# Local attention on eight cores: the probability-value products of two pairs of heads together in every second step

### What does this kernel compute?

```python
sim = jnp.einsum('bhwid,bhwjd->bhwij', bq, bk)
mask = (i < j) | (i > j + WINDOW) | (j == -1)
sim = jnp.where(mask, -jnp.finfo(sim.dtype).max, sim)
attn = jax.nn.softmax(sim, axis=-1)
out = jnp.einsum('bhwij,bhwjd->bhwid', attn, bv)
...
o = o.transpose(0, 2, 1, 3).reshape(b, n, INNER)
x = x + o @ wo
```

### What was edited?

At s = 3 TensorE and VectorE no longer handle the value product of pair 0. At s = 4 they handle pairs 0 and 1, and at s = 6 pairs 2 and 3. On TensorE these products now stand ahead of the transposes of the step, where they stood behind them. The wait for `V` and `V2` moves with the first product from s = 3 to s = 4. No operation is added or dropped.

```diff
@@ -567,13 +567,14 @@
 
                 if s < FP and s % 2 == 0:
                     f_scores(l, b, s // 2)
+                if s == 4:
+                    pe.wait_ge(S["f_v", b], (l + 1) * 2)
+                    pe.wait_ge(S["f_v2", b], (l + 1) * 2 * 16)
+                if 4 <= s and s % 2 == 0:
+                    f_pv(l, b, s - 4)
+                    f_pv(l, b, s - 3)
                 if 2 <= s < FP + 2:
                     f_transposes(l, b, s - 2)
-                if s == 3:
-                    pe.wait_ge(S["f_v", b], (l + 1) * 2)
-                    pe.wait_ge(S["f_v2", b], (l + 1) * 2 * 16)
-                if 3 <= s:
-                    f_pv(l, b, s - 3)
 
             def f_wo(l, b):
 
@@ -1326,12 +1327,13 @@
                 if 1 <= s < FP + 1:
                     dve.wait_ge(S["f_exp", b], k)
                     dve.reciprocal(pair_rows(frs, b, s - 1), pair_rows(fsum, b, s - 1)).then_inc(S["f_rsum", b], 1)
-                if 3 <= s:
-                    dve.wait_ge(*bank_filled(("f_o", l, b, s - 3)))
-                    t, free = bank_to_read(("f_o", l, b, s - 3))
-                    dve.tensor_copy(OT[:, b, s - 3, :], t[:, 0:SEQ]).then_inc(S["f_oT", b], 1)
-                    dve.wait_ge(S["f_oT", b], k - 2)
-                    dve.sem_inc(free, 1)
+                if 4 <= s and s % 2 == 0:
+                    for i in (s - 4, s - 3):
+                        dve.wait_ge(*bank_filled(("f_o", l, b, i)))
+                        t, free = bank_to_read(("f_o", l, b, i))
+                        dve.tensor_copy(OT[:, b, i, :], t[:, 0:SEQ]).then_inc(S["f_oT", b], 1)
+                        dve.wait_ge(S["f_oT", b], l * FP + i + 1)
+                        dve.sem_inc(free, 1)
 
             def f_wo(l, b):
```

### What does the profiler show before the change?

One profiled execution on the slowest core, in us unless ns is written; L12 is line 12 of the kernel. 1 busy time (PEld: TensorE's weight loads), 2 busy tenths in 40 slices (PEclk: granted clock), 3 DMA queues, 4 the chain that ended last, 5 costly groups with the idle time before them and its releaser, 6 DMA issues.

```text
span 207.6 us, 4168 instructions; the slowest of 8 cores (205.1 to 207.6 us)
## 1 busy us (share of the span) xinstructions
PE 188.1 (91%) x1392; PEld 118.7 (57%) x1392; DVE 145.7 (70%) x406; ACT 128.1 (62%) x294; POOL 60.7 (29%) x70
## 2 busy tenths in 40 slices
PE   6999999995899999999999978999998999987871
PEld 2685555664577756755645666856784444353440
DVE  2693987785357886889766755554667279889992
ACT  2248254578281396775559979465766584974681
POOL 2029330034160000314442254600000004768920
PEclk9999999998899999999999999999999999999999
DMA  6854249990000000212422000000000000000001
GB/s 139 260 218 149 101 97 262 302 293 18 3 0 3 5 0 3 101 51 105 129 75 53 5 3 0 3 2 3 0 2 0 0 0 0 5 0 0 0 2 51
DMA packets 5156, 12.66 MB, mean 61 GB/s; under 512 B 880, under 2 KB 1424, under 8 KB 4880
## 3 DMA queue, kind: packets, MB, share of 16 engines
q1 hardware_dynamic: 5136, 12.41, 19.7%
HBM read 6.87 MB, written 0.26 MB: 34 GB/s over the span
## 4 chain that ended last, share of the span: by engine, by line
PE 66%; DVE 19%; issue 7%; ACT 4%; POOL 2%; DVEq 0%; ACTq 0%; POOLq 0%
PE banks L527 6%; PE banks L614 4%; PE banks L512 4%; PE banks L428 4%; PE banks L447 4%; PE banks L587 4%; PE banks L706 3%; PE banks L807 3%; PE banks L691 3%; DVE MS L1318 3%; PE banks L544 3%; PE banks L667 3%; PE banks L469 3%; DVE heads L1606 2%; PE banks L470 2%
## 5 line engine op out<-in xcount | busy, mean ns | idle before, releaser
L1663 POOL TENSOR_TENSOR QK<-QK,swapped 128x512 f32<-128x512 f32 x16 | 20.3, 1271 | 56.0 <-DMA swapped<-sines 55.9
L1017 ACT ACTIVATE MS<-MS,fnm 128x128 f32<-128x128 f32 x64 | 24.8, 390 | 4.7 <-DVE fnm L1318 3.5
L1689 POOL TENSOR_TENSOR MS<-MS,frs 128x512 f32<-128x512 f32 x16 | 16.5, 1039 | 38.0 <-DVE frs L1328 38.0
L1318 DVE CUSTOM_DVE_ANT_0 MS<-banks,W,qn 128x128 f32<-128x128 f32 x64 | 18.5, 348 | 11.0 <-PE banks L527 9.8
L979 ACT ACTIVATE squares<-banks 128x512 f32<-128x512 f32 x16 | 9.6, 597 | 18.6 <-DVE sines L1285 18.6
L1414 DVE TENSOR_REDUCE nmax<-banks 128x4 f32<-128x1024 f32 x16 | 18.8, 1218 | 1.6 <-PE banks L667 1.3
L1090 ACT ACTIVATE PT<-banks 128x1024 f32<-128x1024 f32 x16 | 15.5, 1018 | 5.1 <-PE banks L691 4.5
L1028 ACT ACTIVATE PP<-banks 128x512 f32<-128x512 f32 x16 | 9.4, 588 | 11.2 <-PE banks L544 10.7
L447 PE MATMUL banks<-W 128*128 128x256 f32 x48 | 14.4, 424 | 0.6 <-DVE W L1234 0.6
L1284 DVE TENSOR_TENSOR QK<-banks,rope 128x512 f32<-128x512 f32 x16 | 11.0, 688 | 5.3 <-PE banks L470 4.3
L1699 POOL TENSOR_TENSOR QK<-W,dt 128x512 f32<-128x512 f32 x3 | 3.1, 1048 | 39.2 <-ACT dt L1137 39.2
(11 more groups left out here) (221 smaller groups left out, 421.5 us busy)
## 6 DMA issues: line engine op xcount, KB each, us to landing
swapped<-sines SPq DMA_DIRECT2D x32, 128.0 KB, 2.1
W<-w SPq DMA_DIRECT2D x1, 1562.0 KB, 18.6
W<-w SPq DMA_DIRECT2D x1, 1561.5 KB, 12.1
V<-V SPq DMA_DIRECT2D x8, 128.0 KB, 7.9
W<-w SPq DMA_DIRECT2D x1, 793.5 KB, 7.0
W<-w SPq DMA_DIRECT2D x1, 642.5 KB, 9.8
W<-w SPq DMA_DIRECT2D x1, 544.0 KB, 8.7
W<-w SPq DMA_DIRECT2D x2, 256.0 KB, 5.5
```

The lines of the kernel that those rows point to most:

```text
L1017: m = A(P, P, ACT.Exp, scale=-1.0, bias=pair_rows(fnm, b, s)[:, i:i + 1], accum_out=pair_rows(fsum, b, s)[:, i:i + 1])
L1318: dve.tensor_tensor_reduce(pair(MS, b, s)[:, c], t[:, a:a + 128], wt("band")[:, i % 2 * 128:i % 2 * 128 + 128], qn[:, 2 * b + i % 2, h:h + ...
L1663: gp.tensor_tensor(QK[:, p, :, tokens(b)], QK[:, p, :, tokens(b)], swapped[:, b, k % NSIN, :, :], ALU.add)\
L1689: gp.tensor_tensor(P, P, pair_rows(frs, b, s - 1).unsqueeze(2).to_broadcast([128, 4, 128]), ALU.mult)\
```

### How fast was the old version?

| what | value |
|---|---|
| time, median of 3 executions | 209.81 us (208.89 to 209.82) |
| profiled execution: span of its slowest core (core 6) | 207.6 us |
| spans of the eight cores in it | 205.1 to 207.6 us |
| TensorE matmuls busy | 188.1 us, 91% |
| VectorE busy | 145.7 us, 70% |
| ScalarE busy | 128.1 us, 62% |
| GpSimd busy | 60.7 us, 29% |
| share of the chain of waits on TensorE, VectorE, issue | 66%, 19%, 7% |

### Faster or slower?

The kernel now needs 1.3% less time.

| | before | after |
|---|---|---|
| time, median of 4 executions | 209.38 us (208.89 to 209.82) | 206.58 us (206.06 to 206.80) |
| ratio | | 0.9873, 95% interval 0.984 to 0.9906 |
| spans of the eight cores in the profiled execution | 205.1 to 207.6 us | 203.6 to 204.2 us |
| TensorE matmuls busy, slowest core | 188.1 us | 186.4 us |
| VectorE, ScalarE, GpSimd busy | 145.7, 128.1, 60.7 us | 145.3, 128.4, 60.6 us |

The profiled execution of the changed kernel took 206.06 us at a span of 204.2 us, and it is the shortest of the four. The kernel is 2.80 us faster. Between the two profiled executions the longest span of a core fell by 3.4 us and the shortest by 1.5 us, and the eight spans lie within 0.6 us of each other instead of 2.5 us; in the other three executions of the change they lie within 1.1 to 1.4 us.

A forecast was written before the change was run, and what follows sets the result against it. The prediction took TensorE to bound the kernel around both attentions. From 209.8 us it took off 2.6 + 0.5 - 0.3 = 2.8 us and predicted 206.9 us, with a range of 204.8 to 209.4.

The forecast's parts named there:

- The hole: Layer 0, first value product of sequence 1: other work fills TensorE's 2.67 us wait for V2, saving about 2.6 us.
- The clock: Spare work behind the layer 0 hole ran 1.1 us slow at a dipped clock; about half, 0.5 us, comes back.
- No net change in layer 1: Layer 1's idle times of 1.08 and 0.61 us for GpSimd: about 0.6 filled before the first, lost before the second.
- The cost of the pairs: Pairs stand ahead of transposes and VectorE copies two results back to back at an attention's end: 0.3 us lost.
- The way to the slower side: Hole returns as GpSimd waits at transposes, four attentions lose about 0.5 us each: 211.8 us; chance of over 0.5% slower 0.09.
- the chain that ends this wait: Layer 0: scores that start earlier also bring forward the chain ending the 1.04 us wait at 57.59; no separate size.

### Why was the prediction right?

The change was forecast to bring 2.8 us, and it brought 2.80: from 209.38 to 206.58 us. The mechanism was the forecast one, but the match to the hundredth is luck. Some terms of the sum were off and offset each other, and all were read from one core of one execution. The forecast started from 209.8 us, a median of three executions (209.38 over four), and its sum gives 207.0 where it says 206.9.

**The main cause.** In the attention of sequence 1 in layer 0, TensorE stood idle for 1.47 to 2.67 us (the hole) at the wait for V2, the shifted copy of the values, while spare products, whose results nobody reads, and the other sequence's scores, which need nothing of V2, stood behind it in the fixed order. V2 is a DMA issued behind the big weight loads. On core 6 it was issued at 31.2 us and landed 17.8 us later, at 49.0, and the value product started at 49.15. The change puts that independent work ahead of the wait, and by the time the value products come up, at 50.0 to 50.6 us, V2 is there. With the pairs in this one attention alone the kernel took 206.05 us. With the pairs in the other three and not in this one it took 209.85 us, no gain against 209.48, the median of the kernel before beside these runs. With the order of before, but V read in place of V2 in this attention so that nothing waits for the DMA (which leaves out the shift), it took 206.40 us. The pairing is not the cause of the gain: it is only what moved the wait.

**The hole, forecast at 2.6 us: right in kind and near in size on the core that was read.** In the profiled executions core 6, with the hole of 2.67 us, went from 207.6 to 203.9 us. Core 7, whose hole was 1.47 us, went from 205.2 to 204.2. The forecast took the hole of one core as a property of the kernel. It is a landing time that differs by core and by execution, and the time is set by the core where it comes latest. In the profiled execution after the change no core waits for it, and the eight spans lie within 0.6 us. The margin is small: with the pairs in the other three attentions only, one core's V2 landed at 50.0 us.

**The clock, forecast at 0.5 us: mis-sized for a core.** The prediction expected about half of the 1.1 us by which the spare products ran slower. The slow clock also caught the scores behind them, 2.02 us for what takes 1.67 at the full clock. Two cores of the kernel before that left the hole within 0.05 us of each other, one with the clock fallen, ended 1.4 us apart, and from the value product to the end the four cores with a fallen clock took 158.5 to 158.7 us against 157.0 to 157.4 on the other four. Four spare products put into the hole kept the clock up on all cores; the time was then 208.71 us against 209.48, a ratio of 0.9987 with an interval that includes 1, and the median of the longest span fell from 207.7 to 206.75 us. For the time of eight cores the term is therefore somewhere between nothing and about 1 us, with 0.95 by spans; on one core it is about 1.4. The Trainium skill, "TensorE: Matmul & The Clock Gate", section "Part 1: The HAM clock gate", describes the clock as gated between 1.2 and 2.4 GHz by TensorE's own activity. The traces agree: the granted clock fell behind five holes of 2.07 to 3.55 us, though not behind three others of 2.10 to 2.58 us, and on no core where spare work filled the hole but for 0.59 us or less.

**No net change in layer 1: right for the two waits, and one was overlooked.** TensorE's waits for GpSimd went from 1.08 and 0.61 us to 0.58 and 1.21. That is 0.10 us more idle time where "no net change" was forecast. But at the end of the attention VectorE now copies two results in a row and frees the second bank late, and the latent attention's scores wait 0.67 us for it; at the same place in layer 0 they wait 0.30 us. With the pairs in the one attention only, layer 1 has the two old waits again and not the new one.

**The cost of the pairs, forecast at 0.3 us: somewhat more.** With the pairs only where the hole was, the median was 0.53 us under that of the full change. The intervals of the two overlap (0.9798 to 0.9916 and 0.984 to 0.9906), so this is a likely size, not a shown one. On core 7, whose clock had not fallen, a hole of 1.47 us brought 1.0 us, which leaves 0.5 us as well, from one execution of each kernel.

**The way to the slower side did not happen.** It was that the hole comes back as waits for GpSimd and each attention loses a pair of products. The first wait for GpSimd behind the old hole shrank from 1.04 to 0.45 us instead. The prediction let earlier scores bring forward the chain that ends this wait. They did, by 4.8 us between the slowest cores of the two executions, but that alone leaves the wait as it was: with V read in place of V2 the scores also start earlier, at 49.86 where they started at 52.91, and the wait is 1.04 us. It shrank because a second value product now stands between the scores and the wait; from the start of the scores to its end 4.34 us pass in both runs.

### What carries over to other kernels?

When several streams share an in-order engine, look for a wait on a DMA that stands ahead of work of another stream, and move the work, not the arithmetic: one place of four held all of the gain here. Before a hole is booked at the size that one core shows, compare all cores; where its end is a DMA landing, the slowest of them is what the time counts. Here the mean hole of the eight cores was 2.1 us, and moving the wait brought 2.8. Pairing operations so that they sit back to back has its own price where the results' buffers are freed one after the other by another engine.

### What did the runs show of the hardware that was not expected?

Holes of nearly equal length did not have equal effects on the clock. In the kernel before, a hole of 2.07 us was followed by a granted clock of 0.76 over 46 to 52 us on core 2, and one of 2.13 us by 1.00 on core 4. With the pairs in the other three attentions, a hole of 2.58 us left the clock at 1.00 and one of 3.55 us brought it to 0.85. A fall costs a core 1.4 to 1.6 us here, well after the hole itself is over. Why one hole had it and the next had not stays open.
